# Pairs of row blocks of w1 and w3 by seven block products in place of eight, in a fused attention and feed-forward layer

## The edit

Row blocks 3 to 18 of w3 (8 pairs) and 19 to 42 of w1 and of w3 (12 pairs each) are taken two at a time. Two row blocks and the two halves of the input dimension make a 2 by 2 matrix of weight blocks, the halves of the input dimension and of the columns one of `XT`'s blocks; their product is formed from seven block products M1 to M7 of 8 matmuls each (the form by Winograd), in place of eight. Four sums of weight blocks are made for each pair, four sums of `XT`'s blocks once (one over the place of a block). Five sums of products follow in the four PSUM banks of a pair and two f32 tiles, and then the gates or silus. A tile is rounded by a conversion to integers and clipped to -1 to 1, on ScalarE (the second step of the first tile by its sign) or on VectorE. The first row blocks keep 4 buffers of quantised weights in place of 7, and w2's first reading has its own five buffers.

```diff
+    XS3, XS1, XS2 = [at("XS%d" % i, R1 + off, 4096, BF16) for i, off in ((3, 49152), (1, 57344), (2, 28672))]
+    OPW = [[at("OPW%d_%d" % (p, i), (R1 + 36864 if p == 0 else R3 + 24576) + i * 4096, 2048, BF16)
+            for i in range(3)] for p in range(2)]
+    OPS4 = [at("OPS4_%d" % p, (R3 + 38912 if p == 0 else R3 + 36864), 1024, BF16) for p in range(2)]
+    OPA = [[OPW[p][i // 2][:, i % 2 * 1024:(i % 2 + 1) * 1024] for i in range(6)] + [OPS4[p][:]]
+           for p in range(2)]
...
-    QNX = [at("QNX%d" % i, R1 + 53248 + i * 4096, 2048, BF16) for i in range(3)]
-    QNL = [at("QNL%d" % i, R3 + 24576 + i * 4096, 2048, BF16) for i in range(4)]
...
-    WT = ([("w1", i) for i in range(NF)] + [("w3", i) for i in range(NF)]
-          + [(w, i) for i in range(NF, NHC) for w in ("w1", "w3")])
+    ND = 3
+    QUAD = [("w3", i, i + 1) for i in range(ND, NF, 2)]
+    QUAD += [(wn, i, i + 1) for i in range(NF, NHC, 2) for wn in ("w1", "w3")]
+    NQ = len(QUAD)
+    WT = [("w1", i) for i in range(NF)] + [("w3", i) for i in range(ND)]
     WK_OF = {t: k for k, t in enumerate(WT)}
-    NWT = len(WT)
+    WP = [(q, two) for q in range(1, NQ) for two in (True, False)]
...
+    def t1_on_act(q):
+        return q <= 8 or q % 2 == 0
...
+    M1, M6, M5, M7, M2, M3, M4 = range(1, 8)
+    P_, V_, C22, C12, C21 = range(1, 6)
+    G22, G11, G12, G21 = range(1, 5)
+    S22, S11, S12, S21 = range(1, 5)
...
+    ABS_N = {-1: 1, 0: 1, 1: 2, 2: 1, 3: 2, 4: 1, 5: 2, 6: 2, 7: 2, 23: 1, 24: 1, 26: 1}
+    for q in range(8, 23):
+        ABS_N[q] = 1 if q % 2 else 3 if q % 4 == 0 else 2
...
-        for hc in range(NHC):
-            if hc >= NF:
-                for hf in range(2):
-                    unit("w1", hc, hf)
+        for hc in range(ND):
             for hf in range(2):
                 unit("w3", hc, hf)
...
+        def quarter(eh, th):
+            return lambda k_: xt3[:, eh * 8 + k_, th * 512:(th + 1) * 512]
+        def summed(t):
+            return lambda k_: t[:, k_ * 512:(k_ + 1) * 512]
+        def product(q, m, i, a, x, first):
+            assert pm.now() == pm_no(q, m) - 1
+            for k_ in range(8):
+                mm = e.matmul(bank(q_bank(q, i)), OPA[q % 2][a][:, k_ * 128:(k_ + 1) * 128], x(k_),
+                              start=(first and k_ == 0), stop=(k_ == 7), skip_group_check=True)
+            mm.then_inc(pm.up(), 1)
+        for q in range(NQ):
+            wait_bank_of_pair(w, q, 0)
+            w.wait_ge(sg if t1_on_act(q) else t1, t1_no(q))
+            product(q, M1, 0, 0, quarter(0, 0), True)
+            wait_bank_of_pair(w, q, 1)
...
+            w.wait_ge(sop, 4 * q + 2)
+            w.wait_ge(xsum, 3)
+            product(q, M6, 1, 5, summed(XS2), True)
+            wait_bank_of_pair(w, q, 2)
+            product(q, M5, 2, 4, summed(XS1), True)
+            wait_bank_of_pair(w, q, 3)
+            w.wait_ge(sop, 4 * q + 3)
+            product(q, M7, 3, 2, summed(XS3), True)
+            w.wait_ge(cp, q + 1)
+            product(q, M2, 0, 1, quarter(1, 0), False)
...
+            w.wait_ge(sop, 4 * q + 4)
+            w.wait_ge(po, po_no(q, V_))
+            product(q, M3, 2, 6, quarter(1, 1), False)
+            w.wait_ge(t2, q + 1)
+            w.wait_ge(xsum, 4)
+            w.wait_ge(po, po_no(q, C22))
+            product(q, M4, 3, 3, quarter(0, 1), False)
...
+        def rounded(slot, which):
+            w.wait_ge(ni, which + 1)
+            return e.activation(STI[slot][:], ST[slot][:], AF.Identity, scale=col(SM, S_NI + which))
+        def which_of(q):
+            return 0 if QUAD[q][0] == "w1" else 1
+        def round_second(q):
+            slot, n = load_of(q, True)
+            w.wait_ge(st_s[slot], n)
+            rounded(slot, which_of(q)).then_inc(r2.up(), 1)
+        def first_tile(q):
+            slot, n = load_of(q, False)
+            w.wait_ge(st_s[slot], n)
+            rounded(slot, which_of(q)).then_inc(r1.up(), 1)
...
+            if q >= 2:
+                w.wait_ge(pm, pm_no(q - 2))
+            w.wait_ge(r1, r1.now())
+            e.activation(OPW[q % 2][0][:], STI[slot][:], AF.Sign).then_inc(sg.up(), 1)
+        def abs_w2(q, lo, hi):
+            for j in list(ABS_OF.get(q, ()))[lo:hi]:
+                i, n = abs_load(j)
+                w.wait_ge(wab_s[i], n)
+                b = WAB[i][:, 0:w2_cols(j)]
                 e.activation(b, b, AF.Abs, accum_out=col(ACC, 192 + j)).then_inc(wa.up(), 1)
+        def copy_m1(q):
+            w.wait_ge(pm, pm_no(q, M1))
+            if QUAD[q][0] == "w1":
+                w.wait_ge(gt, gq_no(q - 1, G21))
+            elif q < 8:
+                w.wait_ge(gt, gates_of(2 + q))
+            elif q < NQ - 1:
+                w.wait_ge(gt, gates_of(NSF - 1) if q == 9 else gq_no(q - 2, G21))
+            else:
+                w.wait_ge(t1, t1_no(q))
+            e.activation(tmp0(q)[:], bank(q_bank(q, 0)), AF.Identity).then_inc(cp.up(), 1)
+        def silu_in_place(q, sil, p):
+            w.wait_ge(po, po_no(q, p))
+            e.activation(sil[:], sil[:], AF.Silu, scale=col(SM, S_NS)).then_inc(si.up(), 1)
+        for i in range(1, ND):
+            slot, n = LOAD[("w", NF + i)]
+            w.wait_ge(st_s[slot], n)
+            rounded(slot, 1).then_inc(rn.up(), 1)
+        round_second(0)
+        first_tile(0)
+        abs_w2(-1, 0, 9)
+        for q in range(NQ):
+            if q + 1 < NQ:
+                round_second(q + 1)
+            copy_m1(q)
+            if q and QUAD[q - 1][0] == "w1":
+                silu_in_place(q - 1, SIL[2], C21)
+            if QUAD[q][0] == "w3":
+                if q + 1 < NQ and t1_on_act(q + 1):
+                    first_tile(q + 1)
+                abs_w2(q, 0, 9)
+            else:
+                abs_w2(q, 0, 2)
+                silu_in_place(q, SIL[3], C22)
+                w.wait_ge(pm, pm_no(q, M2))
+                w.wait_ge(gt, gq_no(q - 1, G11))
+                e.activation(SIL[0][:], bank(q_bank(q, 0)), AF.Silu, scale=col(SM, S_NS)).then_inc(si.up(), 1)
+                abs_w2(q, 2, 9)
+                silu_in_place(q, SIL[1], C12)
...
+        def sum_x(dst, eh, th, eh2, th2, s):
+            w.wait_ge(td, 8)
+            w.wait_ge(ta, 8)
+            w.wait_ge(spl_s[s], 16)
+            e.tensor_tensor(dst[:].rearrange("p (c t) -> p c t", t=512), quarter(eh, th), quarter(eh2, th2),
+                            ALU.subtract).then_inc(xsum.up(), 1)
...
+        def clip(dst, src):
+            return e.tensor_scalar(dst, src, -1.0, 1.0, ALU.max, ALU.min)
...
+        def clip_second(q):
+            slot, _ = load_of(q, True)
+            w.wait_ge(r2, q + 1)
+            wait_operands_free(q)
+            clip(OPW[q % 2][1][:], STI[slot][:]).then_inc(t2.up(), 1)
+        def first_tile(q):
+            slot, n = load_of(q, False)
+            w.wait_ge(st_s[slot], n)
+            e.tensor_scalar(STI[slot][:], ST[slot][:], col(SM, S_NI + (QUAD[q][0] == "w3")), None,
+                            ALU.mult).then_inc(step.up(), 1)
+            wait_operands_free(q)
+            after()
+            clip(OPW[q % 2][0][:], STI[slot][:]).then_inc(t1.up(), 1)
+        def s_op(q, i):
+            assert sop.now() == 4 * q + i - 1
+            op = OPA[q % 2]
+            if i == 1:
+                wait_operands_free(q)
+                w.wait_ge(t2, q + 1)
+                t = e.tensor_tensor(op[4], op[2], op[3], ALU.add)
+            elif i == 2:
+                w.wait_ge(sg if t1_on_act(q) else t1, t1_no(q))
+                w.wait_ge(sop, 4 * q + 1)
+                t = e.tensor_tensor(op[5], op[4], op[0], ALU.subtract)
+            elif i == 3:
+                t = e.tensor_tensor(op[2], op[0], op[2], ALU.subtract)
+            else:
+                w.wait_ge(sop, 4 * q + 2)
+                t = e.tensor_tensor(op[6], op[1], op[5], ALU.subtract)
+            t.then_inc(sop.up(), 1)
+        def result(q, p):
+            assert po.now() == po_no(q, p) - 1
+            t0, t1_ = tmp0(q), tmp1(q)
+            if p == P_:
+                w.wait_ge(pm, pm_no(q, M6))
+                w.wait_ge(cp, q + 1)
+                t = e.tensor_tensor(t0[:], bank(q_bank(q, 1)), t0[:], ALU.add)
+            elif p == V_:
+                w.wait_ge(pm, pm_no(q, M5))
+                w.wait_ge(po, po_no(q, P_))
+                if QUAD[q][0] == "w3" and q == NQ - 1:
+                    w.wait_ge(t1, t1_no(q))
+                t = e.tensor_tensor(t1_[:], bank(q_bank(q, 2)), t0[:], ALU.add)
+            elif p == C22:
+                w.wait_ge(pm, pm_no(q, M7))
+                w.wait_ge(po, po_no(q, V_))
+                t = e.tensor_tensor(t1_[:], bank(q_bank(q, 3)), t1_[:], ALU.add)
+            elif p == C12:
+                w.wait_ge(pm, pm_no(q, M3))
+                dst = SIL[1] if QUAD[q][0] == "w1" else t1_
+                if QUAD[q][0] == "w3":
+                    w.wait_ge(gt, gq_no(q, G22))
```

(270 more changed lines are left out.)

141 lines of the change are left out of this document (68 added, 73 removed).

## The computation

```python
def ternary_quant(w):
    s = jnp.mean(jnp.abs(w))
    q = jnp.clip(jnp.round(w / s), -1.0, 1.0) * s
    return w + jax.lax.stop_gradient(q - w)
# w1, w3: (HIDDEN, D); w2: (D, HIDDEN)
x = layernorm(x + attention(x, Wq, bq, Wk, bk, Wv, bv))
h1 = jnp.einsum('bsd,hd->bsh', x, ternary_quant(w1))
h3 = jnp.einsum('bsd,hd->bsh', x, ternary_quant(w3))
g = jax.nn.silu(h1) * h3
x = layernorm(x + jnp.einsum('bsh,dh->bsd', g, ternary_quant(w2)))
```

## Where the time went without the edit

| | before |
|---|---|
| time, median (lowest) | 1320.82 us (1320.11) |
| profiled execution, its own time | 1321.54 us |
| its span | 1319.9 us (cores 1317.2 to 1319.9) |
| TensorE busy | 1266.7 us, 96% |
| VectorE busy | 838.8 us, 64% |
| ScalarE busy | 450.4 us, 34% |
| moved by DMA | 321.52 MB, mean 244 GB/s |

### One profiled run, no edit

How to read it: one execution, slowest core, us unless ns; L and a number is a source line. 1 busy time by engine, 2 the same in 40 slices (tenths; PEclk the granted TensorE clock), 3 DMA queues, 4 the chain that set the end, 5 groups by cost and what they waited for, 6 DMA issues and landing times.

```text
span 1319.9 us, 18689 instructions; the slowest of 8 cores (1317.2 to 1319.9 us)
## 1 busy us (share of the span) xinstructions
PE 1266.7 (96%) x6824; PEld 616.7 (47%) x6824; DVE 838.8 (64%) x1205; ACT 450.4 (34%) x552; POOL 79.1 (6%) x150
## 2 busy tenths in 40 slices
PE   4999999999978999899999999999999999999995
PEld 1444566665655444344444444444444444444442
DVE  0221466777776556877777676676794388585863
ACT  0031487877888554133323223220010400000014
POOL 4000000000000000000100000000001000000000
PEclk9999999999999999999999999999999999999998
DMA  9999999999899999799998888885453855444426
GB/s 156 178 252 291 315 272 269 278 268 273 241 274 301 333 344 333 255 336 339 335 300 274 272 257 256 269 263 178 155 180 108 299 192 183 152 146 152 131 101 230
DMA packets 47761, 321.52 MB, mean 244 GB/s; under 512 B 5296, under 2 KB 5552, under 8 KB 11824
## 3 DMA queue, kind: packets, MB, share of 16 engines
q1 hardware_dynamic: 26640, 188.12, 44.4%
q0 software_dynamic: 21024, 132.13, 35.8%
HBM read 324.42 MB, written 16.78 MB: 259 GB/s over the span
## 4 chain that ended last, share of the span: by engine, by line
PE 82%; DMA 11%; DVE 3%; ACT 2%; issue 1%; POOL 1%; ACTq 0%; DVEq 0%; SPq 0%; POOLq 0%
PE ps L681 35%; PE ps L738 22%; PE ps L569 8%; DMA ST<-w_sb 7%; PE ps L597 5%; PE ps L619 5%; DMA X<-xT 4%; PE ps L554 3%; PE ps L544 3%; ACT PT L779 1%; ACT ST L763 1%; PE ps L666 1%; DVE QNE L946 0%; ACT XB L805 0%; DVE QNX L946 0%
## 5 line engine op out<-in xcount | busy, mean ns | idle before, releaser
L681 PE MATMUL ps<-XT,QNL 128*128 128x512 bf16 x1984 | 428.5, 379 | 0.0
L681 PEld LDWEIGHTS ps<-XT,QNL 128*128 128x128 bf16 x1984 | 194.1, 98 | 233.9
L738 PE MATMUL ps<-W2Q,G 128*128 128x512 bf16 x1376 | 297.5, 379 | 0.8 <-DVE G L1150 0.6
L738 PEld LDWEIGHTS ps<-W2Q,G 128*128 128x128 bf16 x1376 | 134.5, 98 | 163.6 <-issue 1.8
L779 ACT ACTIVATE PT<-ps 128x768 bf16<-128x768 f32 (+3 forms) x176 | 148.8, 867 | 79.9 <-PE ps L597 77.8
L946 DVE SCALAR_TENSOR_TENSOR QNL<-ST,SM,QNL 128x1024 bf16<-128x1024 f32 x124 | 159.3, 1285 | 13.6 <-DVE QNL L944 0.9
L569 PE MATMUL ps<-X,WQ 128*128 128x512 bf16 x512 | 130.2, 379 | 0.6 <-DVE SM L983 0.5
L763 ACT ACTIVATE ST<-ST 128x1024 f32<-128x1024 f32 (+1 forms) x79 | 108.1, 1369 | 60.8 <-DMA ST<-w_sb 60.8
L849 ACT ACTIVATE SIL<-ps,SM 128x512 f32<-128x512 f32 x52 | 35.8, 688 | 270.3 <-PE ps L681 270.3
L946 DVE SCALAR_TENSOR_TENSOR W2Q<-W2F,SM,W2Q 128x1024 bf16<-128x1024 f32 x88 | 110.9, 1260 | 9.5 <-DVE W2Q L944 0.5
L876 ACT ACTIVATE W2F<-W2F 128x2048 f32<-128x2048 f32 (+1 forms) x44 | 82.1, 1867 | 85.4 <-DMA W2F<-w_sb 85.4
(11 more groups left out here) (72 smaller groups left out, 850.5 us busy)
## 6 DMA issues: line engine op xcount, KB each, us to landing
ST<-w_sb SPq DMA_DIRECT2D x167, 1024.0 KB, 10.7
W2F<-w_sb POOLq DMA_DIRECT2D x80, 1024.0 KB, 9.3
X<-xT POOLq DMA_DIRECT2D x16, 512.0 KB, 49.9
WQ<-wq_sb POOLq DMA_DIRECT2D x16, 512.0 KB, 12.0
XR<-xq POOLq DMA_DIRECT2D x8, 1024.0 KB, 33.3
x1spill<-XR POOLq DMA_DIRECT2D x8, 1024.0 KB, 13.6
out<-X SPq DMA_DIRECT2D x7, 1024.0 KB, 4.0
W2F<-w_sb POOLq DMA_DIRECT2D x8, 768.0 KB, 7.5
```

The costliest lines, as they stand in the source:

```text
L681: mm = e.matmul(bank(b), qn(k)[:, ec * 128:(ec + 1) * 128], XT[:, ec * 1024 + hf * 512:ec * 1024 + (hf + 1) * 512], start=(ec == 0), stop= ...
L738: return e.matmul(bank(t), G[hc][:, t * 128:(t + 1) * 128], W2Q[j % 5][:, hl * 512:(hl + 1) * 512], start=(hc == 0), stop=(hc == NHC - 1))
```

## Timing with the edit

New time over old: 0.9644, so faster.

The kernel takes 1273.55 us (the lowest is 1273.06), against 1320.82 before: a ratio of 0.9644, 95% interval 0.9616 to 0.9672. That is faster, by 47 us. The profiled execution took 1273.06 us, and its slowest core's span is 1271.5 us (cores 1263.3 to 1271.5).

What follows compares the result with a forecast made beforehand. TensorE, busy for all 222.0 of 222 us where the change acts, was taken to set the pace. 1320.8 us less 55.2 for dropped matmuls plus 8 of allowance gave 1274 us, expected between 1264 and 1304.

Steps and rivals of the forecast that it cites:

- The main term: In TensorE's 32 pairs, each loses 8 of its 64 matmuls: 1.73 us per pair, 55.2 us in all, every one on the path.
- the side engines would fit, tightly: Beside a pair of 12.08 us, VectorE was put at about 11.0 us and ScalarE's fullest at about 11.9.
- VectorE's work: Five results, four operand sums, clips and four gates: about 11.0 us for a w3 pair, as much for w1.
- the limit that the prediction feared: In the pairs, slow forms would cost VectorE 14.2 us (w3) or 16.3 (w1), more than the pair's 12.08.
- ScalarE's heaviest pair: Three passes of w2 and one rounding at about 2 us, five small ones at 0.69: about 11.9 us.
- The way to the slower side (1358 us): In the pairs, slow sums, conversions and clips make VectorE take 479 us instead of 442; about 1358 us; slower 0.07.
- The 8 us of allowance: 8 us added for late tiles passing to products, the turn into the first pair, and four quantised-weight buffers instead of seven.
- The four buffers of quantised weights in place of seven: Fewer buffers for quantised weights were expected to cost time, within the shared 8 us; no price of their own.
- The turn into the first pair: Before the first pair stands a sum over 4,096 columns; its loss was within the shared 8 us.
- The third place: In VectorE's fixed order a late tile passes straight on to a product; its loss was within the shared 8 us.
- The transfers: The same bytes in less time raise the transfers' share from 0.79 to about 0.90, which still fits.

## Review

### Why the prediction was right

**The main term, the matmuls that are no longer issued, was right in mechanism and in size, and it is the cause of the outcome.** It was put at 8 of 64 matmuls for each of 32 pairs, 1.73 us each, 55.2 us, all on the path. The stretch from w3's first matmul to w2's product fell from 464.5 to 412.6 us. With eight matmuls put back in each pair (M1 computed twice), and all else as in the change, it took 465.7 us. So the matmuls are worth 53.1 us there: 55.2 less about 2 us of waits that only the shorter pair shows. That kernel as a whole took 1326.9 us, 0.4% above the kernel before, so the rest of the change, taken together, gives nothing.

**That the side engines would fit, tightly, was right.** VectorE's work was put at about 11.0 us for a w3 pair, and as much for a w1 pair, in a pair of 12.08 us. From the trace after, the w3 pair's terms are 5 results at 0.69, 4 sums at 0.69, a clip at 1.23 and 4 gates at 0.75, in all 10.4 us. VectorE's busy time beside a pair of usual length on core 0 is 7.9 to 10.2 us for w3's pairs and 10.5 to 11.2 for w1's, so w1's are the tighter ones. More of VectorE could still be used. When one of the sums of weight blocks was made once more in each pair, the kernel took 1276.3 us and the pair grew by 0.03 us on average. When it was made four times more, the kernel took 1318.6 us, the pair grew by 1.28 us, and TensorE waited for VectorE in nearly every pair. So the limit that the prediction feared is real, but about 1.9 us of VectorE's time away on average. ScalarE's heaviest pair was put at about 11.9 us, though the terms named for it (four passes at 2 us, five small ones at 0.69) add up to 11.45. It was sought in a pair with three passes over w2. The fullest ones are w3's later pairs, where the conversions weigh most, with up to 11.4 us.

**The way to the slower side (1358 us) needed the sums, conversions and clips to run at the slow form's 1.285 us for 1,024 columns.** They did not: the bf16 sum took 0.69 us for 1,024 columns, and for 2,048 columns the conversion on VectorE took 1.285 us and the clip of integers 1.23. The Trainium skill, page VectorE: DVE Perf Modes, section "Mode 2×_1P — pack two bf16 into one 32-bit read", says that a two-tensor operation on 16-bit tensors whose elements lie side by side gives two results a cycle. The trace agrees, with 0.69 us for the sum against 1.285 for the two-tensor instruction of before, whose input is f32.

**The 8 us of allowance were right in sum, but two of the three places named for them were wrong, and no place had a price of its own. So it is partly luck that 1274 us came within a microsecond of the measured time.** The four buffers of quantised weights in place of seven cost nothing: the time up to w3's first matmul is 541.7 us against 541.8. The turn into the first pair costs next to nothing: its loads follow without a gap, and the three single row blocks of w3 in front of it take 22.4 us against 22.1. The third place was right, a late tile that passes on to a product, but it passed by ScalarE's fixed order as well as VectorE's. In the tenth pair ScalarE stood 2.43 us behind a tile of w2's first reading, and two products waited 1.11 and 0.98 us. All waits in the pairs come to 0.4 to 2.4 us on the eight cores.

Not foreseen was w2's product, which starts with one tile quantised where the kernel before had three: 1.2 us more before it and 2.1 more in it on the mean core. Its late tile hangs on the eight 1 MB reloads of the residual, which stand in front of it. With these reloads issued later the late tile moved with them, from behind the fifth group of 32 matmuls to behind the ninth, and the kernel took 1280.5 us, 7 us more. The reloads alone are not the cause of TensorE's wait: in the kernel before they made VectorE wait 21.19 us for a tile of w2, and TensorE's waits around this product were 0.8 us in all. That three tiles quantised ahead in place of one make this difference is argued from the two traces; no run quantised more of them ahead. The sum over the mean core is -51.9 + 2.1 - 0.1 = -49.9 us; the slowest core gained 48.4, as the cores now end up to 8 us apart, where before it was under 3.

**The transfers** were put at a share of 0.90 and stand at 0.96 in the first eight pairs and 0.82 in the others; they did not set the pace of the pairs, which stayed at 12.08 us in both.

### What to carry to other kernels

Where one engine is busy all the time and the others have a fifth or more of theirs free, count what the change takes from that engine in instructions, price them by the spacing of the trace, and then check each side engine's work per repetition against the new, shorter repetition: that priced the main term here to within about 2 us of 55. Make this check for the fullest repetition, as a mean over a stage hides it. An allowance for losses should be looked for at the stage's end as well, where the next stage's first tiles used to be ready ahead of time. Moving a burst of transfers does not remove what it collides with.

### What the runs showed of the hardware

VectorE's neighbouring independent instructions overlap: a sum that lasts 0.69 us is followed by the next instruction 0.61 us after its start. Where each sum waits for a semaphore of the one in front, they stand 0.79 us apart, as in the run with four more sums in each pair (the line with x4 stands for four sums).

```profile
789.53 0.69 DVE L1459 TENSOR_TENSOR OPW<-OPW 128x1024 bf16<-128x1024 bf16 x1
...
790.14 0.68 DVE L1488 TENSOR_TENSOR SIL<-ps,SIL 128x512 f32<-128x512 f32 x1
...
800.58 3.07 DVE L1457 TENSOR_TENSOR OPW<-OPW 128x1024 bf16<-128x1024 bf16 x4
...
803.75 0.69 DVE L1459 TENSOR_TENSOR OPW<-OPW 128x1024 bf16<-128x1024 bf16 x1
```

A wait of TensorE can cost more than its length. After the idle 2.88 us before w2's sixth group, core 2 of the changed kernel ran at a granted clock of 0.54, near the lower of its two levels (1.2 of 2.4 GHz), for the next 3.7 us, and only 10 weight loads stand in them; then at 1.00, with 56 in 12 us. By that rate 3.7 us hold about 17, so an estimate from these rows puts the slow stretch at some 1.6 us on top of the wait.

```profile
994.30:998.00 3.70, 3.62 (x9) 1.30 (x10) 3.49 (x4) 0.00 (x0) 0.53 (x1) 0.54 0.45 164
998.00:1010.00 12.00, 11.95 (x56) 5.49 (x56) 11.38 (x13) 0.00 (x0) 1.60 (x3) 1.00 0.65 225
```
